# Two blocks of the shared experts moved behind the attention, and gathered rows summed two tiles at a time

## What was changed

The shared experts of blocks 0 and 1 are computed between the last counts of the router and the first transposes of the expert pairs, around the products that make the table of tiles, in buffers of their own (TSS, TSH) and in other banks of PSUM. Their sums are added to X before the first pair's gate products may start. After the pairs only blocks 2 and 3 are left. `routed` now takes two tiles at a time into two neighbouring parts of a bank, and `combined` adds both in one instruction; the pairs of tiles are placed at two points of each pass of the loop instead of three. The diagonal matrices get a fourth buffer, paid for by a smaller TW, and ScalarE makes them at other points.

```diff
@@ -39,7 +39,7 @@
 NXG = 7
-NDG = 3
+NDG = 4
 EARLY, LATE = (5, 4, 3), (2, 1, 0)
@@ -256,6 +256,7 @@
         bounds = sb("bounds", [1, len(EARLY)], i32, experts)
+        TSS, TSH = ([sb(f"{name}{i}", [H0, CH], f32, experts) for i in range(2)] for name in ("TSS", "TSH"))
         delta = sb("delta", [P, E0], f32, experts)
@@ -281,7 +282,7 @@
         TI = sb("TI", [2 * HP, T], bf16, lk)
-        TW = sb("TW", [3 * HP, T], f32, lk)
+        TW = sb("TW", [3 * HP, 2 * CH], f32, lk)
         OH = [sb(f"OH{i}", [P, CH], f32, lk) for i in range(4)]
@@ -400,9 +401,9 @@
-        def routed_sums():
-
-            return PS[:, 6 * BANK:6 * BANK + P]
+        def routed_sums(i=0, n=1):
+
+            return PS[:, 6 * BANK + i * P:6 * BANK + (i + n) * P]
@@ -784,6 +785,26 @@
+            def shared(q, gates=(0, 1), ups=(2, 3)):
+
+                x = slice(q * CH, (q + 1) * CH)
+                for i in range(2):
+                    u = 2 * q + i
+                    if u >= 2:
+                        pe.wait_ge(sem("shared_hidden"), u - 1)
+                    for k, b in ((0, gates[i]), (1, ups[i])):
+                        mm(bank(b)[0:H0, :], wshg[:, k * SH + i * H0:k * SH + (i + 1) * H0], XT[:, x], start=True,
+                           stop=True).then_inc(sem("shared_psum"), 1)
+
+            def shared_down(q, hidden, b):
+
+                pe.wait_ge(sem("shared_hidden"), 2 * q + 2)
+                for t in range(4):
+                    o = bank(b)[:, t * P:(t + 1) * P]
+                    for i in range(2):
+                        last = mm(o, hidden[i][:, t * P:(t + 1) * P], wshd[:, i, :], start=(i == 0), stop=(i == 1))
+                last.then_inc(sem("shared_down"), 1)
+
             sums_turned(7, 0)
@@ -792,12 +813,17 @@
             mm(totals, cb("onesb"), earlier[:, :], start=False, stop=True, skip_group_check=True).then_inc(sem("single_psum"), 1)
+            shared(0, (3, 5), (4, 6))
             pe.wait_ge(sem("single_ready"), TABLE_COLS)
...
             last.then_inc(sem("table_psum"), 1)
+            shared(1, (3, 5), (4, 6))
+            shared_down(0, TSH, 7)
+            pe.wait_ge(sem("table_ready"), 1)
+            shared_down(1, TSH, 2)
@@ -855,6 +881,7 @@
             pair_turned(2)
+            pe.wait_ge(sem("shared_added"), 2)
             pair_gates(0)
@@ -863,37 +890,15 @@
-            def shared(q):
-
-                x = slice(q * CH, (q + 1) * CH)
-                for i in range(2):
-                    u = 2 * q + i
-                    if u >= 2:
-                        pe.wait_ge(sem("shared_hidden"), u - 1)
-                    for k, b in ((0, i), (1, 2 + i)):
-                        mm(bank(b)[0:H0, :], wshg[:, k * SH + i * H0:k * SH + (i + 1) * H0], XT[:, x], start=True,
-                           stop=True).then_inc(sem("shared_psum"), 1)
-
-            def shared_down(q):
-
-                pe.wait_ge(sem("shared_hidden"), 2 * q + 2)
-                if q >= 2:
-                    pe.wait_ge(sem("shared_added"), q - 1)
-                for t in range(4):
-                    o = bank(4 + q % 2)[:, t * P:(t + 1) * P]
-                    for i in range(2):
-                        last = mm(o, SHH[i][:, t * P:(t + 1) * P], wshd[:, i, :], start=(i == 0), stop=(i == 1))
-                last.then_inc(sem("shared_down"), 1)
-
-            def routed(t):
-
-                pe.wait_ge(sem("weights_spread"), t + 1)
-                if t >= 1:
-                    pe.wait_ge(sem("routed_added"), t)
-                for k in EARLY + LATE:
+            def routed(p):
+
+                pe.wait_ge(sem("weights_spread"), 2 * p + 2)
+                if p >= 1:
+                    pe.wait_ge(sem("routed_added"), p)
+                for t, k in ((t, k) for t in (2 * p, 2 * p + 1) for k in EARLY + LATE):
                     g = PLACE[t, k]
                     pe.wait_ge(sem(f"gathered{g % IN_FLIGHT}"), 16 * (g // IN_FLIGHT + 1))
-                    last = mm(routed_sums(), DG[:, t % NDG, k, :], GB[:, t, k, :], start=(k == EARLY[0]), stop=(k == LATE[-1]),
+                    last = mm(routed_sums(t % 2), DG[:, t % NDG, k, :], GB[:, t, k, :], start=(k == EARLY[0]), stop=(k == LATE[-1]),
                               skip_group_check=True)
@@ -922,18 +927,15 @@
             weight_sums()
-            for q in range(NC):
-                shared(q)
-                if q == 0:
-                    weight_sums_turned()
-                shared_down(q)
-                if q == 0:
-                    column_sums()
-                if q == 1:
-                    router_rows()
-                if q >= 1:
-                    routed(q - 1)
-            routed(NC - 1)
+            shared(2)
+            weight_sums_turned()
+            shared(3)
+            shared_down(2, SHH, 4)
+            column_sums()
+            routed(0)
+            shared_down(3, SHH, 5)
+            router_rows()
+            routed(1)
@@ -942,7 +944,7 @@
-                pe.wait_ge(sem("routed_added"), 4 * q + 4)
+                pe.wait_ge(sem("routed_added"), 2 * q + 2)
                 if q >= 1:
@@ -1006,7 +1008,7 @@
                         pe.wait_ge(sem("ti_ready"), 2 * q + 2)
-                        mm(bank(2 if i == 0 else 1), cf("selw")[64:96, i * P:(i + 1) * P], TW[64:96, x], start=True,
+                        mm(bank(2 if i == 0 else 1), cf("selw")[64:96, i * P:(i + 1) * P], TW[64:96, q % 2 * CH:(q % 2 + 1) * CH], start=True,
                            stop=True).then_inc(sem("weights_psum"), 1)
@@ -1041,17 +1043,14 @@
                 if q < NC - 1:
-                    routed(4 * q + 4)
+                    routed(2 * q + 2)
                 else:
...
                 fills(q)
-                if q < NC - 1:
-                    routed(4 * q + 5)
                 lookup(q)
                 if q < NC - 1:
-                    routed(4 * q + 6)
-                    routed(4 * q + 7)
+                    routed(2 * q + 3)
                     chunk_turned(q + 1)
@@ -1230,6 +1229,16 @@
+            def shared_silu(u, gate, silu):
+
+                act.wait_ge(sem("shared_psum"), 2 * u + 1)
+                if u >= 2:
+                    act.wait_ge(sem("shared_hidden"), u - 1)
+                A(silu[u % 2][:, :], bank(gate[u % 2])[0:H0, :], ACT.Silu).then_inc(sem("shared_silu"), 1)
+
+            for u in range(4):
+                shared_silu(u, (3, 5), TSS)
+
             def pair_out(i):
@@ -1281,21 +1290,15 @@
                 if t >= NDG:
-                    act.wait_ge(sem("routed_psum"), t - NDG + 1)
+                    act.wait_ge(sem("routed_psum"), (t - NDG) // 2 + 1)
                 for k in range(TOP0):
...
-            for u in range(2 * NC):
-                if u == 2:
-                    act.wait_ge(sem("pair_down"), PAIRS0)
-                    weights_spread(0)
-                if u >= 4:
-                    weights_spread(u - 3)
-                act.wait_ge(sem("shared_psum"), 2 * u + 1)
-                if u >= 2:
-                    act.wait_ge(sem("shared_hidden"), u - 1)
-                A(SHS[u % 2], bank(u % 2)[0:H0, :], ACT.Silu).then_inc(sem("shared_silu"), 1)
+            act.wait_ge(sem("pair_down"), PAIRS0)
+            for u in range(4, 2 * NC):
+                shared_silu(u, (0, 1), SHS)
+                weights_spread(u - 4)
@@ -1344,13 +1347,14 @@
                 nc.scalar.copy(TI[:, x], PS[0:64, 2 * BANK:3 * BANK]).then_inc(sem("ti_ready"), 1)
-                nc.scalar.copy(TW[64:96, x], PS[64:96, 2 * BANK:3 * BANK]).then_inc(sem("ti_ready"), 1)
+                nc.scalar.copy(TW[64:96, q % 2 * CH:(q % 2 + 1) * CH], PS[64:96, 2 * BANK:3 * BANK]).then_inc(sem("ti_ready"), 1)
                 for m in range(2):
...
+            weights_spread(4)
             weights_spread(5)
@@ -1360,15 +1364,13 @@
                     weights_spread(4 * q + 6)
+                    weights_spread(4 * q + 7)
                 lookup_out(q)
-                if q < NC - 1:
-                    weights_spread(4 * q + 7)
                 if q < NC - 2:
                     weights_spread(4 * q + 8)
+                    weights_spread(4 * q + 9)
                 table_ahead(ACT.Sqrt)
                 deviation2(q)
-                if q < NC - 2:
-                    weights_spread(4 * q + 9)
                 if q < NC - 1:
@@ -1845,11 +1847,31 @@
+            def shared_hidden(q, ups, silu, hidden):
+
+                for i in range(2):
+                    u = 2 * q + i
+                    dve.wait_ge(sem("shared_silu"), u + 1)
+                    dve.wait_ge(sem("shared_psum"), 2 * u + 2)
+                    if u >= 2:
+                        dve.wait_ge(sem("shared_down"), u // 2)
+                    TT(hidden[i][:, :], bank(ups[i])[0:H0, :], silu[i][:, :], ALU.mult).then_inc(sem("shared_hidden"), 1)
+
+            def shared_added(q, b):
+
+                dve.wait_ge(sem("shared_down"), q + 1)
```

(61 more changed lines are left out.)

## What the kernel has to compute

```python
x = x + _L0_attn_ref(_layernorm(x), ...)                       # 8 heads of width 2, leaky scores
h = _layernorm(x)
scores = sigmoid(h @ gate_w)                                   # 64 experts
_, topk_idx = top_k(scores + gate_bias, 6)
topk_w = take_along_axis(scores, topk_idx, axis=1)
topk_w = topk_w / (topk_w.sum(-1, keepdims=True) + 1e-20) * 2.5
routed = sum over experts e of mask[e][:, None] * ((silu(h @ g[e]) * (h @ u[e])) @ d[e])   # inner width 96
shared = (silu(h @ sh_gate) * (h @ sh_up)) @ sh_down           # inner width 192, all tokens
x = x + routed + shared
x = x + _L1_attn_ref(_layernorm(x), ...)                       # a lookup in the first token's row
x = x + _L1_ffn_ref(_layernorm(x), ...)                        # 8 experts, the best 2
```

## Baseline

| | before |
|---|---|
| median of 3 runs | 844.79 us (841.27 to 845.6) |
| the profiled execution's own time | 845.3 us, span 843.5 us |
| TensorE busy | 717.8 us (85%) |
| VectorE busy | 606.4 us (72%) |
| ScalarE busy | 509.9 us (60%) |
| GpSimd busy | 389.1 us (46%) |
| TensorE in the chain that ended last | 68% |
| mean granted TensorE clock | 0.915 of full |

### One profiled run, no edit

The page is one execution under the profiler, slowest core; times in us unless marked ns, Lnnn a source line. Parts: engine busy times, 40 slices in busy tenths (PEclk is TensorE's granted clock), DMA queues, the critical chain, the costliest instruction groups (busy, mean ns, idle before and its releaser), DMA issues.

```text
span 843.5 us, 18181 instructions
## 1 busy us (share of the span) xinstructions
PE 717.8 (85%) x6269; PEld 428.2 (51%) x6273; DVE 606.4 (72%) x1375; ACT 509.9 (60%) x791; POOL 389.1 (46%) x534
## 2 busy tenths in 40 slices
PE   4789999999999999982599999897876785999990
PEld 2422222322322233321599989755533533999990
DVE  5899999899989999976477765435677673444442
ACT  4778888888888878870244456544544332655550
POOL 4140002064216422767587766776740333455552
PEclk9999999999999999995799999997667757999996
DMA  8999999999999965127365567522322303233336
GB/s 258 293 293 297 315 300 299 301 310 299 309 310 324 399 278 220 43 64 174 103 170 171 168 190 200 157 54 86 99 71 94 111 33 92 38 47 48 53 44 162
DMA packets 83652, 153.45 MB, mean 182 GB/s; under 512 B 10746, under 2 KB 75738, under 8 KB 81898
## 3 DMA queue, kind: packets, MB, share of 16 engines
q1 hardware_dynamic: 57914, 128.55, 49.2%
q0 software_dynamic: 12784, 17.40, 9.1%
q10 hardware_dynamic: 12864, 6.33, 2.7%
HBM read 127.06 MB, written 111.83 MB: 283 GB/s over the span
## 4 chain that ended last, share of the span: by engine, by line
PE 68%; DVE 10%; ACT 9%; issue 5%; DMA 3%; POOL 3%; SPq 1%; POOLq 0%; DVEq 0%; ACTq 0%
PE PS L695 14%; PE PS L681 8%; PE PS L1078 7%; PE PS L670 7%; PE PS L829 4%; PE PS L831 4%; PE PS L847 4%; PE PS L1088 4%; PE PS L896 3%; ACT PB L1214 2%; PE PS L813 2%; ACT PB L1217 2%; PE PS L1025 2%; ACT PS L1209 1%; PE PS L1009 1%
## 5 line engine op out<-in xcount | busy, mean ns | idle before, releaser
L1773 DVE TENSOR_SCALAR PS<-PS 128x1024 f32<-128x1024 f32 x241 | 286.2, 1227 | 16.1 <-PE PS L670 12.5
L1214 ACT ACTIVATE PB<-PS 128x1024 f32<-128x1024 f32 x192 | 195.5, 1025 | 39.1 <-PE PS L681 33.1
L695 PE MATMUL PS<-PB,VS 128*32 128x256 f32 x2048 | 163.8, 392 | 0.1
L1486 POOL DMA_INDIRECT slots_scratch<-XN,slot x96 | 93.0, 969 | 50.6 <-ACT PB L1214 25.9
L1539 POOL DMA_INDIRECT GB<-y_scratch,slotc x96 | 91.8, 957 | 37.3 <-issue 26.2
L670 PE MATMUL PS<-QS,KP 64*128 64x512 bf16 (+1 forms) x640 | 99.1, 339 | 10.4 <-ACT PB L1214 4.0
L681 PE MATMUL PS<-QM,KP 64*128 64x512 bf16 (+1 forms) x640 | 100.4, 343 | 2.2 <-DVE PS L1773 2.0
L1577 POOL DMA_INDIRECT sums_scratch<-YO,XG x39 | 60.7, 1556 | 58.7 <-DVE YO L2192 57.2
L681 PEld LDWEIGHTS PS<-QM,KP 64*128 64x128 bf16 x640 | 25.7, 93 | 103.2 <-issue 50.0
L1078 PE MATMUL PS<-XTT,WB 128*128 128x128 f32 x624 | 76.0, 275 | 0.0
L1217 ACT ACTIVATE PB<-PS 128x1024 f32<-128x1024 f32 x64 | 64.8, 1026 | 13.8 <-PE PS L681 12.6
(11 more groups left out here) (346 smaller groups left out, 1345.7 us busy)
## 6 DMA issues: line engine op xcount, KB each, us to landing
y_scratch<-YP SPq DMA_DIRECT2D x80, 128.0 KB
slots_scratch<-slots_scratch SPq DMA_DIRECT2D x1, 8768.0 KB, 33.1
W0GU<-in_w0gu SPq DMA_DIRECT2D x1, 6144.0 KB, 48.2
XP<-slots_scratch ACTq DMA_DIRECT2D x80, 64.0 KB
XP<-slots_scratch SPq DMA_DIRECT2D x80, 64.0 KB
W1GU<-in_w1gu SPq DMA_DIRECT2D x8, 512.0 KB
W0D<-in_w0d SPq DMA_DIRECT2D x1, 3072.0 KB, 16.9
XG<-slots_scratch SPq DMA_DIRECT2D x39, 68.5 KB, 2.0
```

Of the source, the lines that this page charges most:

```text
L695: last = mm(PS[32 * j:32 * j + 32, at:at + HALF], VS[:, n, g * HG + j, :], PB[u // 2 % 3][:, 2 * (j % 2) + j // 2, q], start=(n == 0 and h ...
L1214: A(PB[u // 2 % 3][:, 2 * hp:2 * hp + 2, :], pair_banks(u).rearrange("p (j q) -> p j q", j=2), ACT.Exp).then_inc(sem("exp_done"), 1)
L1486: gp.indirect_dma_start(slots0_dram.rearrange("b p d -> (b p) d"), bass.IndirectOffsetOnAxis(ap=slot0[:, t, k:k + 1], axis=0), XN[:, t, 0: ...
L1773: TS_(pair_banks(u), pair_banks(u), 4.0, 0.0, ALU.mult, ALU.max).then_inc(sem("relu_done"), 1)
```

## On the chip

Run time went down by 1.5%.

The changed kernel takes 830.19 us (median of 4 runs, 828.95 to 834.67) against 844.57 us for the kernel before: a ratio of 0.9846, 95% interval 0.9801 to 0.9891. The profiled execution has a span of 828.5 us against 843.5. Measured again later the same kernel gave 833.76 us (829.32 to 837.34), ratio 0.9855 (0.982 to 0.9889). Single executions of one and the same program thus differ by up to 8 us, and a single profile or a median of a few executions has to be read with that in mind.

What follows compares the result with a forecast made beforehand. The prediction took TensorE's chain of waits between the first layer's experts and the second's attention as the bound, with gathers limiting the gain there. Its sum was 844.8 - 8 - 4 + 1, about 833.5 us, range 827 to 841.

Steps and rivals of the forecast that it cites:

- The loop gives 4 us: Loop over the attention blocks of the second layer: 1 to 1.5 us saved on each of three passes, 4 us in all.
- sums in pairs leave fewer waits between lookup and the next block: Loop over the blocks: paired sums wait less behind the lookup, part of the 1 to 1.5 us a pass.
- ScalarE's spreads of weights leave the path ahead of the square root: Loop over the blocks: two ScalarE spreads leave the path, part of the 1 to 1.5 us a pass.
- The stage behind the pairs gives 8 us, being held by the gathers and not by compute: Expert pairs' end to block 0's transposes: about 13 us less compute, but gathers allow only 8 us, transposes at about 568.5.
- The 60th gather: Gathered row set 60 of 96, needed by tile 3's sum: issued near 564.5, landed by 567.5.
- The moved blocks fit into the gap, at a cost of 1 us: Gap after the attention: moved work ends about 408.5, first transposes start 408.9; cost zero to plus 2, taken as 1.
- The fear of a half clock in the gap: Gap after the attention: at half clock the moved work holds the expert pairs up by 3 us or so.
- The way to the other side: Half clock in the gap, pairs 5 us late, second part's 4 us taken back: 849 us; slower by over 0.5% 0.06.

## Review

### Why the prediction was right

The total was right: 833.5 us forecast (its terms add up to 833.8), 830.19 and later 833.76 measured, inside the range of 827 to 841. Its parts were not. The stage behind the expert pairs was to give 8 us, less 1 us for the moved blocks, and the transposes of block 0 came only 0.7 us earlier; the loop was to give 4 us and gave 12.9. That these two errors nearly cancel is luck, and the hit of the total is owed to it.

**The main cause of the gain is that two sums of gathered rows now run without a wait between them, which lets them leave the path of the loop over the blocks of layer 1's attention.** The three passes from block 0 to block 3 became 12.9 us shorter in the first profile, of the 15.0 us of span, and 9.5 us in the second. Before, the sum of one tile stood between the selection products and the lookup; it took 2.86 us in the first pass, but VectorE worked beside it on what the lookup needs, so that it held the lookup back by 1.1, 0.3 and 1.1 us in the three passes. Behind the lookup two more sums were parted by 1.30, 3.29 and 0.88 us of waiting for VectorE's addition. With two regions of PSUM two sums fit into the time in which VectorE does its index arithmetic (in the first pass they hang over by 1 us), and the other two follow the lookup in one go, 4.43 us. The waits and sums behind the lookup gave 6.1 us and the sum ahead of it 2.5, which is 8.6 of the 12.9; the other 4.3 are for the most part TensorE's clock in the first pass, at half before and at full after. That this needs the pairing, not only the new places, was shown by putting single sums at the new places: 854.8 us, 1% slower than before the change, because the second sum waited 5.78 us in TensorE's queue for an addition that VectorE's queue holds behind the arithmetic and the router's choice. That it is the wait and not the number of additions was shown by adding the two halves with two instructions: 833.04 us, beside 833.76 for the change itself. With the pairs of sums alone, all shared blocks left where they were, the kernel took 837.48 us, a ratio of 0.9875, and its three passes were 8.6 us shorter than before. What is not shown is the share of the fourth buffer of diagonal matrices: no kernel had sums in pairs with three buffers, nor single sums at their old places with four. The slow kernel with single sums had four, so the buffer alone does not bring the gain at the new places.

Point by point:

- *The loop gives 4 us.* It gave 12.9 in the first profile. The step that failed was "sums in pairs leave fewer waits between lookup and the next block", with 1 to 1.5 us put on each of three passes. The mechanism was right, and behind the lookup it gave 6.1 us, 1.4 to 2.9 a pass. Another 6.8 us came ahead of the lookup, which the prediction did not count: 2.5 us because the tile's sum left the path, and 4.3 us that are mostly the clock. In the first pass the stretch from the transposes of weights to the lookup took 8.5 us at 2.4 GHz, where it had taken 13.1 at 1.2 GHz with the sum in it. With the pairs of sums alone it took 10.2 us, its selection products at 1.2 GHz.
- *ScalarE's spreads of weights leave the path ahead of the square root.* They did: in the second pass of the kernel before, the square root came 1.6 us after its input was ready, behind a spread and a table load. In the changed kernel the table is loaded before its input is there. But once two sums run without a wait between them, the spreads' order costs nothing that shows in the time: with the spreads back at their old places the kernel took 833.46 us, against 833.76.
- *The stage behind the pairs gives 8 us, being held by the gathers and not by compute.* The mechanism was right, the size was not. With the blocks moved and nothing else, the chain of waits through the stage was GpSimd's gathers from end to end. But the transposes came at 576.00 instead of 568.5, 0.7 us earlier than before. The 60th gather was put near 564.5, counted back from a last one near 612, and taken as fixed. The last one really fell at 615.5 and the stream also had waits, so the 60th stood at 565.81 before; after the change it came at 570.87, since the pairs ended 3.1 us later and the stream lost 2 us more. Behind the waits TensorE ran at half clock: 3.41 us for a down product of 2.05, and 4.81 for two sums. Against the pairs' end the stage did shorten, by 3.8 us in the first profile and by 2.3 in the second. With four gathers in flight, the one thing changed, the gather came 3 us earlier against the pairs' end and the stage was 4 us shorter than in the first profile.
- *The moved blocks fit into the gap, at a cost of 1 us.* They did. Counted from the router's last counts the pairs start 0.3 us later than before, and leaving the two blocks out altogether gave 831.28 us, a ratio of 0.9799 with an interval that overlaps that of the change. The fear of a half clock in the gap did not come true: the down products there took 1.95 and 2.02 us.
- *The way to the other side*, 849 us by a late start of the pairs, did not happen: the late start was 1.5 us, of which 1.1 were there at the last counts already. The way to a slower kernel that the runs did show is one the prediction did not name: the new places with single sums.

Moving the two blocks had a ratio of 0.9952 by itself, some 4 us for about 13 us of compute taken out of the stage. In that kernel the rest went into waiting for gathers; in the changed one half clock behind the waits came on top. The ratios of the two parts, 0.9875 and 0.9952, multiply to 0.9828, which lies within the interval of the whole.

Not settled: why the expert pairs ran 135.5 us instead of 133.9. That part is the same program in both. With the two blocks left out it was 134.7, with the sums alone 134.9, with both halves of the change 134.1 to 135.9 in different runs, so a good deal of it is spread between runs. Also open is what decides at which point of the loop the clock falls, and with it whether the first pass takes 24 us or 29.

### What to carry to other kernels

Where two engines hand work to and fro, a second region of PSUM is worth more than the one instruction that it saves: it lets a group of products be placed where the other engine is busy with something else. Before moving a piece of work into an idle stretch, look where the engine it must hear from has its answer in its own queue; the same move without that gave +1% instead of -1.5%. And when compute is taken off a stage, count back from the slowest stream that feeds the stage, and let that stream's start move with whatever starts it instead of taking its times as fixed.

### What the runs showed of the hardware

- GpSimd issued an indirect gather each 1.26 us (0.95 busy, 0.30 between), whether three or four were in flight.
- TensorE's clock fell to 1.2 GHz behind stretches with gaps and stayed there while it was fully busy: with spare products ahead of the stretch it fell at about 610 us, after TensorE had been busy 2.81 of the 4 us from 606 to 610, and from 612 to 615 us the granted clock was 0.50 with TensorE busy 3.00 of 3.00 us. The Trainium skill, page "TensorE: Matmul & The Clock Gate", section "HAM oscillation — how this bites in real kernels", has it that idle gaps bring the clock down and that the work behind them pays. The trace agrees for the waits for gathers (0.50 from 565 to 570 us behind them). Spare work ahead of a stretch did not keep the clock up in it: it took 11.9 us instead of 12.6.
- A short stage and a long first pass of the loop came together. The stage is the stretch from the end of the expert pairs to block 0's transposes. With three gathers in flight, sums in pairs and only two shared blocks left in the stage, four profiles have a stage of 28.1 to 28.6 us and a first pass of 28.2 to 29.0, and four a stage of 29.3 to 31.6 us and a first pass of 24.0 to 24.7. In the long passes the selection products took 1.11 us each, in the short ones 0.64. With four gathers in flight both were short, 26.1 us and 24.5, 26.7 and 24.0. Why is open.
